# Reordering VectorE's and GpSimd's work in the loop over blocks of a linear-attention transformer

### What does this kernel compute?

```python
def favor(x, omega):                      # features of q and k, 16 heads of 16
    xs = x * dh ** (-0.25)
    u = einsum('bshd,dm->bshm', xs, omega)
    h = 0.5 * sum(xs * xs, -1)
    return concatenate([exp(u - h), exp(-u - h)], -1) * m ** (-0.5)

# first half: h = layernorm(x) * (1 + ca) + sa, then 3 layers, x is 2 x 2048 x 256
for l in range(3):
    Qf, Kf, v = favor(out @ Wq + bq), favor(out @ Wk + bk), out @ Wv + bv
    a = causal_linear_attention(Qf, Kf, v)     # running sums of k v^T and of k, quotient
    h = layer_norm(out + a @ Wo + bo)
    out = layer_norm(h + relu(h @ W1 + bf1) @ W2 + bf2)
x = x + ga * out
# second half: h = layernorm(x) * (1 + cb) + sb, then 2 layers of local attention
# (window 128, 8 heads of 64, rotary) and a gated GELU feed-forward, x = x + gb * result
```

### What does the change do?

On VectorE the steps of an iteration get another order. Both `add_bv` of the next block, its `splits(.., "v")` and both `running` now close the iteration, behind all three steps of norm2; `norm2_b` stood at the head of the following iteration, between the two `add_bv`. `norm1_b` and, where weights are split, `splits` change places with the masks; `normaliser` goes ahead of `masks(n, 0)`; several `rounded` move. On GpSimd `low_hidden(m, 2)`, `rsqrt`, `add_bf2` (now for block w), `add_bo` (now for n + 1), `low_hidden` and `splits` move. In `split`, the waits that the second half's weights need are taken from a table and written ahead of the calls instead, in front of the same steps.

```diff
--- before.py
+++ after.py
@@ -1537,15 +1537,10 @@
             H, L = turned_x(slot)
             e.tensor_tensor(L[:, k, :], PS[:, bank, :], H[:, k, :].bitcast(F), ALU.subtract).then_inc(*lo.up(n, k))
 
-        FREED = {12: f_pk.at(31), 13: f_pq.at(31), 14: f_pv.at(31), 15: f_wo.at(31), 16: f_wo.at(31), 17: f_ga[5].at(7), 18: f_ga[5].at(7),
-                 19: f_up[4].at(7), 20: f_up[4].at(7), 21: f_dn[5].at(7), 22: f_dn[5].at(7), 23: f_dn[5].at(7)}
-
         def split(p):
             e.wait_ge(*s_w[p % 2].at(p))
             if p == P2 + 3:
                 e.wait_ge(*e_up.at(23, 7))
-            if p - P2 in FREED:
-                e.wait_ge(*FREED[p - P2])
             for h, _, s in split_parts(p):
                 t = e.tensor_copy(h, s)
             t.then_inc(*d_wh.up(p))
@@ -1817,55 +1812,59 @@
         rounded(0, 1)
         splits(2, "a")
         add_bv(2, 0)
+        add_bv(2, 1)
+        splits(2, "v")
+        running(2, 0)
+        running(2, 1)
         for n in range(2, 24):
             w, m, z = n - 1, n - 2, n - 3
-            splits(n, "v")
-            if z >= 0: norm2_b(z)
-            add_bv(n, 1)
+            carry(n)
             rounded(m, 2)
-            running(n, 0)
-            running(n, 1)
-            carry(n)
+            rounded(m, 3)
             add_wo(w)
             norm1_s(w)
+            normaliser(n)
             masks(n, 0)
-            normaliser(n)
-            rounded(m, 3)
             norm1_c(w)
+            rounded(m, 4)
             state(n, 0)
-            rounded(m, 4)
             masks(n, 1)
+            rounded(m, 5)
+            rounded(m, 6)
+            state(n, 1)
+            norm1_b(w)
+            masks(n, 2)
+            if n < 6: prologue(n + 2)
             splits(n, "m0")
-            rounded(m, 5)
-            state(n, 1)
-            rounded(m, 6)
-            masks(n, 2)
-            norm1_b(w)
-            rounded(m, 7)
+            splits(n, "m1")
+            if z in CH3: norm3_s(z)
             state(n, 2)
             masks(n, 3)
-            splits(n, "m1")
             lower(w, 0, 0, 1, a_h, d_h)
             lower(w, 1, 1, 1, a_h, d_h)
             if n < 23: lower(n + 1, 0, 2, 0, a_x, d_x)
             if n < 23: lower(n + 1, 1, 3, 0, a_x, d_x)
-            if z in CH3: norm3_s(z)
+            rounded(m, 7)
+            splits(n, "m2")
+            if n < 6: modulate_a(n + 2)
             state(n, 3)
             if n < 23: scale_num(n, 0)
             if n < 23: scale_num(n, 1)
+            if z in CH3: norm3_c(z)
+            if n < 23 and m >= 0: add_down(m)
             if n < 23: rounded(w, 0)
-            if n < 23 and m >= 0: add_down(m)
-            if z in CH3: norm3_c(z)
-            splits(n, "m2")
-            if n < 6: prologue(n + 2)
+            if n < 23: rounded(w, 1)
+            if z in CH3: norm3_b(z)
+            if n < 23: splits(n + 1, "a")
+            if n < 6: modulate_b(n + 2)
             if n < 23 and m >= 0: norm2_s(m)
-            if z in CH3: norm3_b(z)
-            if n < 6: modulate_a(n + 2)
-            if n < 6: modulate_b(n + 2)
-            if n < 23: rounded(w, 1)
-            if n < 23: splits(n + 1, "a")
+            if n < 23 and m >= 0: norm2_c(m)
+            if n < 23 and m >= 0: norm2_b(m)
             if n < 23: add_bv(n + 1, 0)
-            if n < 23 and m >= 0: norm2_c(m)
+            if n < 23: add_bv(n + 1, 1)
+            if n < 23: splits(n + 1, "v")
+            if n < 23: running(n + 1, 0)
+            if n < 23: running(n + 1, 1)
 
         def low_x(u):
             if not 0 <= u < NU:
@@ -2125,6 +2124,7 @@
                 split(P2 + 4)
             largest(u, 0)
             if u == 30:
+                e.wait_ge(*f_pq.at(31))
                 split(P2 + 13)
             if i == 0:
                 low_h(q)
...
@@ -2381,38 +2387,39 @@
         rsqrt(("p", 3))
         key_state(1, 2)
         key_state(1, 3)
+        add_bf2(0)
         low_hidden(0, 0)
-        features_of(1 if 2 == 2 else 2)
         splits(2, "a")
+        add_bo(2)
         for n in range(2, 24):
             w, m, z = n - 1, n - 2, n - 3
             low_attention(w, 0)
             low_attention(w, 1)
+            low_hidden(m, 2)
             scale_queries(n, 0)
             scale_queries(n, 1)
-            low_hidden(m, 2)
-            add_bo(n)
+            if n < 23 and n + 1 == 19: gate_rows(0)
+            rsqrt(("1", w))
+            low_hidden(m, 4)
             key_state(n, 0)
-            low_hidden(m, 4)
-            rsqrt(("1", w))
+            key_state(n, 1)
+            if n < 6: rsqrt(("p", n + 2))
+            if n < 23 and n + 1 == 19: gate_rows(1)
             low_hidden(m, 6)
-            key_state(n, 1)
+            splits(n, "v")
+            splits(n, "m1")
             key_state(n, 2)
-            splits(n, "m1")
-            splits(n, "v")
-            if n < 23 and n + 1 == 19: gate_rows(0)
-            add_bf2(m)
+            if z in CH3: rsqrt(("3", z))
+            splits(n, "m2")
+            key_state(n, 3)
+            if n < 23: add_bf2(w)
             if n < 23: low_hidden(w, 0)
-            if z in CH3: rsqrt(("3", z))
+            if n < 23: splits(n + 1, "a")
+            if n in (2, 11): features_of(1 if n == 2 else 2)
             if n < 23 and m in CH3: add_bias(m)
-            if n < 23 and n + 1 == 19: gate_rows(1)
-            if n < 23 and n + 1 in (2, 11): features_of(1 if n + 1 == 2 else 2)
-            splits(n, "m2")
-            if n < 23: splits(n + 1, "a")
-            key_state(n, 3)
-            if n < 6: rsqrt(("p", n + 2))
+            if n < 23 and m >= 0: rsqrt(("2", m))
             splits(n, "m0")
-            if n < 23 and m >= 0: rsqrt(("2", m))
+            if n < 23: add_bo(n + 1)
 
         def table(u):
             if 0 <= u < NU:
```

More of the change, by code:

```diff
@@ L2141, in _ @@
             if u == 30:
+                e.wait_ge(*f_pv.at(31))
                 split(P2 + 14)
             if u == 32:
+                e.wait_ge(*f_wo.at(31))
                 split(P2 + 15)
@@ L2211, in _ @@
             if u == 29:
+                e.wait_ge(*f_pk.at(31))
                 split(P2 + 12)
             if u == 37:
+                e.wait_ge(*f_ga[5].at(7))
                 split(P2 + 17)
@@ L2216, in _ @@
                 split(P2 + 18)
+                e.wait_ge(*f_up[4].at(7))
                 split(P2 + 19)
@@ L2219, in _ @@
                 split(P2 + 20)
+                e.wait_ge(*f_dn[5].at(7))
                 split(P2 + 21)
```

### What does the profiler show before the change?

One profiled execution on the slowest core, in us unless ns is written; L12 is line 12 of the kernel. 1 busy time (PEld: TensorE's weight loads), 2 busy tenths in 40 slices (PEclk: granted clock), 3 DMA queues, 4 the chain that ended last, 5 costly groups with the idle time before them and its releaser, 6 DMA issues.

```text
span 2751.0 us, 61572 instructions
## 1 busy us (share of the span) xinstructions
PE 2623.2 (95%) x21416; PEld 2146.2 (78%) x21416; DVE 2193.6 (80%) x5242; ACT 1512.4 (55%) x3109; POOL 1430.1 (52%) x1406
## 2 busy tenths in 40 slices
PE   6899999999999999999888999999999999999998
PEld 3588887878888887888676788888878778888877
DVE  5768877777677777888998888888888888888875
ACT  3354445444544454445336666676757666766661
POOL 2334433444343345444576765656666666676753
PEclk9899999999999999999999999999999999999999
DMA  3100000010000010000111100000011000010001
GB/s 101 28 9 9 17 2 17 9 34 6 1 1 8 11 34 20 17 17 24 57 36 45 32 16 11 17 14 15 30 29 32 28 24 24 29 32 29 18 26 44
DMA packets 77731, 65.63 MB, mean 24 GB/s; under 512 B 15394, under 2 KB 72698, under 8 KB 77434
## 3 DMA queue, kind: packets, MB, share of 16 engines
q1 hardware_dynamic: 77434, 61.70, 7.6%
HBM read 49.10 MB, written 12.58 MB: 22 GB/s over the span
## 4 chain that ended last, share of the span: by engine, by line
PE 41%; DVE 5%; issue 3%; POOL 2%; ACT 1%; DMA 0%; DVEq 0%; SPq 0%; ACTq 0%; POOLq 0%
PE PS L273 34%; PE PS L813 3%; PE PS L766 1%; PE PS L775 1%; PE PS L843 1%; DVE PS L1916 1%; DVE PT L1932 0%; PE PS L873 0%; DVE SQ L1896 0%; ACT PR L1335 0%; PE PS L724 0%; DVE KQ L1903 0%; DVE PX L1532 0%; POOL SM L2444 0%; DVE SM L1921 0%
## 5 line engine op out<-in xcount | busy, mean ns | idle before, releaser
L1133 ACT ACTIVATE FB<-PS,BC 128x512 f32<-128x512 f32 x192 | 132.1, 688 | 373.5 <-PE PS L273 232.2
L1335 ACT ACTIVATE PR<-PS,SM 128x256 f32<-128x256 f32 (+1 forms) x512 | 279.1, 554 | 103.4 <-DVE SM L1921 101.9
L1683 DVE TENSOR_TENSOR U<-PS,CST 128x512 f32<-128x512 f32 x384 | 238.4, 683 | 61.1 <-PE PS L273 61.1
L2310 POOL TENSOR_TENSOR RL<-FB,RH 128x512 fp32r<-128x512 f32 x96 | 125.3, 1305 | 233.7 <-DVE RH L1661 233.7
L1916 DVE CUSTOM_DVE_ANT_0 PS<-PS,MSK 128x256 f32<-128x256 f32 (+1 forms) x512 | 202.7, 436 | 47.1 <-PE PS L273 45.9
L273 PE MATMUL PS<-W2H,RH 128*128 128x256 f32 x768 | 227.4, 296 | 0.3 <-DVE RL L1664 0.3
L2444 POOL TENSOR_TENSOR SM<-SM,COL 128x8 f32<-128x8 f32 x128 | 215.0, 1679 | 10.6
L273 PE MATMUL PS<-W2H,RL 128*128 128x256 f32 x768 | 215.9, 281 | 0.0
L273 PE MATMUL PS<-W2L,RH 128*128 128x256 f32 x768 | 215.7, 281 | 0.0
L2322 POOL TENSOR_TENSOR SBD<-SBD,TMP 128x256 f32<-128x256 f32 x84 | 63.6, 757 | 223.2 <-DVE TMP L1675 223.2
L273 PE MATMUL PS<-X1H,W1H 128*128 128x512 f32 x384 | 159.4, 415 | 9.5 <-ACT FB L1133 7.6
(11 more groups left out here) (264 smaller groups left out, 8850.8 us busy)
## 6 DMA issues: line engine op xcount, KB each, us to landing
PX<-in_L_attn_x SPq DMA_DIRECT2D x16, 512.0 KB, 4.1
TB<-in_k_rot SPq DMA_DIRECT2D x64, 128.0 KB, 2.1
SG<-in_L_attn_W SPq DMA_DIRECT2D x24, 256.0 KB, 2.7
xp_scratch<-PX SPq DMA_DIRECT2D x8, 512.0 KB, 3.0
xs_scratch<-X SPq DMA_DIRECT2D x64, 64.0 KB, 1.5
ZS<-xs_scratch SPq DMA_DIRECT2D x16, 256.0 KB, 2.9
GG<-xp_scratch SPq DMA_DIRECT2D x7, 512.0 KB, 3.9
out<-GG SPq DMA_DIRECT2D x7, 512.0 KB, 4.3
```

Of the source, the lines that this page charges most:

```text
L1133: e.activation(FB[:, hb % 2, :], PS[:, 5, :], ACT.Relu, bias=BC[:, l % 2, 4 + hb:5 + hb]).then_inc(*a_re.up(n, hb))
L1335: t = e.activation(PR[:, par, 256 * i + lo:256 * i + hi], PS[:, 3 + par, 256 * i + lo:256 * i + hi], ACT.Exp, bias=S[:, 40 + 2 * g + i:41 ...
L1683: e.tensor_tensor(heads(U[:, u % 6, :], 4), heads(PS[:, g, :], 4), bcast(CM, 4), ALU.mult).then_inc(*d_mk.up(n, u))
L2310: e.tensor_tensor(RL[:, r, :], FB[:, 0, :], RH[:, r, :].bitcast(F), ALU.subtract).then_inc(*p_rl.up(n, hb))
```

### What were the times without the change?

| | |
|---|---|
| median of 3 runs | 2752.46 us (2744.09 to 2752.75) |
| profiled execution, time | 2752.75 us |
| its span | 2751.0 us |
| TensorE (PE) busy | 2623.2 us (95%) |
| VectorE (DVE) busy | 2193.6 us (80%) |
| ScalarE (ACT) busy | 1512.4 us (55%) |
| GpSimd (POOL) busy | 1430.1 us (52%) |
| PE busy in 300 to 500, 500 to 700, 700 to 900 us | 197.74, 195.71, 197.76 us of 200 |

### What did the forecast say?

TensorE was taken as the bound in the first half. From 2752 us, -15 for the bias-addition wait, +1 for late masks, +1 for the last layer and 0 for second-half waits gave 2739 us, range 2730 to 2751.

### What happened to the run time?

Change in run time: +0.77%.

The change made the kernel slower: 2773.23 us median (2766.88 to 2775.44) against 2749.07 us before (2744.09 to 2752.75) in the same comparison, a ratio of 1.0077 with a 95% interval of 1.0058 to 1.0095 (it is taken over more executions than the two medians and is not their quotient). The profiled execution has a span of 2767.5 us against 2751.0.

The account below looks back on a forecast made before the run.

Parts of the forecast that it names:

- VectorE work as such stays the same: First-half loop: moving the norm steps leaves VectorE's amount of work unchanged; TensorE is the busy engine, so the saving reaches the end.
- The mask term: Third mask group, behind norm1's closing step of 1.66 us: it just fits; +1 us in all for blocks where it does not.
- The last-layer term: Last layer: the norm also waits for a reload and GpSimd's additions while holding up the additions behind it; +1 us.
- The first term: TensorE's wait for the second bias addition to the values goes in about 21 blocks, 0.75 us each: -15 us.
- The zero for the waits written ahead of the second half's weights: Second half: the added explicit waits stand where the old ones stood, so they cost 0.
- The rival way: Norm ahead of masks takes 2.69 us, masks 0.8 us late in 21 blocks, last layer stalled: about 2762 us; slower, chance 0.08.

### Why was the prediction wrong?

I forecast 2739 us, faster by 13 us; it came out at 2773 us, slower by 24 us.

**The main cause.** The time was lost on VectorE, to two GpSimd steps, the low half of hidden block 6 and the output-bias addition, that the change put beside closing steps of layer norms which had just been placed ahead of something TensorE waits for. With the first alone moved away the kernel took 2748.8 us, with the second alone 2749.2. With nothing but these two moved away from the norm steps, and VectorE's new order kept, the kernel took 2733.9 us, a ratio of 0.9934 (0.9905 to 0.9963) to the kernel before; the changed kernel is at 1.0077. With GpSimd's whole old list and VectorE's new one it took 2735.9 us (ratio 0.9962). So VectorE's reordering alone is worth -10 us (-6 to -15 by the interval), close to my forecast of -13, and with it in place GpSimd's reordering cost some 30 us, which my sum did not hold at all. GpSimd's new order under VectorE's old one was not run.

**The step that failed: "VectorE work as such stays the same".** The prediction priced the moved norm steps at the durations that they had in their old places. The instructions stayed the same, their durations did not. VectorE's busy time rose from 2193.6 to 2308.6 us. The closing step of a norm reads two operands from on-chip memory, and beside GpSimd it slows down: norm1's takes 1.66 us alone, 2.14 us beside one addition to the key state, and 3.17 us with a low half behind that addition; norm2's in the last layer takes 2.69 us with one low half partly beside it and 5.55 us with two low halves and the output-bias addition. Moving only GpSimd's instruction brought 3.17 down to 2.14 and 5.55 to 2.69, so it is what runs beside the step, not the step's place or its data. The Trainium skill states the rule, in "SBUF — State Buffer", section "Who interferes with whom": a VectorE instruction with two SBUF inputs contends with a GpSimd instruction that reads SBUF. The traces agree in kind (SBUF is the on-chip memory where the kernel keeps its tiles, PSUM the one that TensorE's products go to): the mask multiplications, which read their large operand from PSUM, kept their duration (683 ns before, 677 after), and so did the statistics with one input (413 and 412 ns). The four masks that took 2.48 us in the kernel before, from 669.78 on, had two GpSimd instructions beside them (the rows below); the four after, 2.47 us from 776.04 on, had none:

```profile
669.54 1.29 POOL L2310 TENSOR_TENSOR RL<-FB,RH 128x512 fp32r<-128x512 f32 x1 [1.64 <-DVE RH L1661]
670.79 0.74 POOL L2322 TENSOR_TENSOR SBD<-SBD,TMP 128x256 f32<-128x256 f32 x1
```

**The mask term, "+1 us in all".** That was the price for all blocks in which the masks would come late. I let the closing step of norm1 stand ahead of the third group of masks with 1.66 us and found that it just fits, with 0.2 us to spare. At 3.17 us it does not: the product of the masked tiles starts in time, breaks off, and ends 1.1 us late, in nearly every block from the sixth on. With the step put back behind the masks blocks 6 to 19 took 16.2 us less, and the kernel 2746.4 us. In the blocks up to the fifth, GpSimd's order holds back the low half, the step takes 2.14 us and fits, which is why the gain shows in these.

**The last-layer term, "+1 us".** The price was for norm2 waiting on a reload and on GpSimd's additions while it held up the bias additions. I took both as short. The last four blocks took 21.1 us more than before. TensorE waited 4.33 us for the bias additions in each of three blocks, 1.86 us in a fourth, and behind the three long waits its granted clock was 0.50 for 4.6, 3.4 and 3.4 us, so that in the block looked at the next two products took 1.48 and 1.98 us instead of 1.08. With the output-bias addition alone back in its old place these blocks took 226.9 us instead of 242.6.

**The first term, -15 us for the wait for the second bias addition, held.** The wait went in every block up to block 19. With the two GpSimd instructions moved away, blocks 2 to 19 took 978.1 us where they took 993.7 before, 15.7 us less. It is spread unevenly: a block in the steady state of the first blocks fell by half a microsecond, from 55.03 to 54.5 us, and the two at the changes of layer, whose waits had been 2.8 us, by 3.4 and 3.3 us. That is more than their wait, and behind each of those waits the granted clock had been 0.50 for 3.4 us. The zero for the waits written ahead of the second half's weights held too: from the end of block 23 on the changed kernel took 1402.7 us, before 1403.0.

**The rival way, to which I had given 8% (slower by over 0.3%), came true in kind and was priced too low.** I named a norm that meets a busy port ahead of the masks, and last-layer blocks stalled by 2 us, and priced them at 2762 us; it came out at 2773. Over blocks 6 to 19 the late masks cost 16.2 us, near the 17 us named, though in fewer blocks and at a slower step (3.17 us, not 2.69); the last layer's blocks were the part mis-sized, with 21.1 us. The slow form was in my own rows: two closing steps of four equal instructions each, one at 1.66 us and one at 2.69 us. The rival took the slower one for a step at a busy port, but I did not lay GpSimd's rows beside the two, and the sum kept 1.66 us. In the kernel before, three instructions of the slower step took 0.48 us each, and the fourth 1.50, beside this low half (the step runs from 644.74 to 647.43):

```profile
645.83 1.32 POOL L2314 TENSOR_TENSOR X0L<-NUM,X0H 128x512 fp32r<-128x512 f32 x1 [9.40 <-ACT X0H L1147]
```

With GpSimd's bias addition moved and the norm in the same place, the norm2 step of the first two layers took 1.67 us.

**What stays open.** With both GpSimd steps moved, a last-layer block still takes 55.9 us and TensorE waits 1.45 us in three of them. The closing step of norm3 runs at 3.81 us beside the addition to the reloaded rows, where it took 1.64 us before. That this is what makes the rest late is read from the trace and was not tried by itself. One block points the same way: with norm1's step put back behind the masks, norm3's step in the last of these blocks ran alone in 1.66 us, norm2's took 4.64 us instead of 5.55, and TensorE's wait there was 2.24 us instead of 4.33.

### What carries over to other kernels?

Before you move a step of VectorE into a gap or ahead of something urgent, write GpSimd's instructions of the same microseconds beside it, and price a step with two operands in on-chip memory at its slow duration if anything of GpSimd's can fall there. When a diff changes the lists of two engines, add up each list's effect by itself, and in the experiment put one engine's list back whole: here it showed that one half of the change gained 10 us and the other, on top of it, lost 30. A step that only "just fits" by the durations of one sample block should carry the price of not fitting, times the number of blocks.

### What did the runs show of the hardware?

- The slowdown was not symmetric. Beside each other, norm1's closing step lost 1.51 us (1.66 to 3.17), while the two GpSimd instructions took 0.90 and 1.47 us, against 0.74 and 1.29 us where no norm step ran beside them: 0.34 us lost together. VectorE lost 1.51 of the 2.03 us that the two take alone.
- The loss goes by instructions. In that step the four equal VectorE instructions took 0.48, 0.96, 1.51 and 0.47 us; the second and third each ended 0.28 us behind one of GpSimd's two. In norm2's closing step of 5.55 us each of the four (1.33 to 1.48 us) ended 0.28 to 0.29 us behind one of four GpSimd instructions of 1.44 to 1.47 us.
- Taking one delay away on the same engine does not free the others. With the closing step of norm2 behind the bias additions in the last layer the 4.3 us waits were gone, but 2.5 us waits for the running sum's users took their place, and of about 18 us hoped for 8.4 came in the last four blocks.
- TensorE's three waits of 4.33 us in the changed kernel were followed by 4.6, 3.4 and 3.4 us at a granted clock of 0.50, the lower level (ahead of the 4.6 us it was low for 2.2 us of the wait itself). As an estimate from these rows, half of such a stretch is lost, 1.7 to 2.3 us for each wait. With GpSimd's old list three waits of 2.05 us were each followed by 3.4 us at 0.50. Behind the wait of 1.86 us in the changed kernel, and behind those of 1.45 to 1.48 us with the output bias back in its old place, the clock stayed at 1.00.
